# A sixteen-image network on one core: layer norm 4 moves to VectorE, outputs are spread over steps, and the prologue is reordered

### Which function is being tuned?

```python
x = x + depthwise3x3(_ln_c(x), sign(clip(w)))         # layer norm 1, 9 taps
t = to_tokens(x)
t = t + moe(_ln_t(t))      # layer norm 2; 4 experts, top 2; gelu(u @ w1 + b1) @ w2 + b2, weighed by gates
x = from_tokens(t)
x = x + window_ratio(_ln_c(x))                        # layer norm 3; box sums over 5 columns, 20 channels
t = to_tokens(x)
u = _ln_t(t)                                          # layer norm 4
h = gelu(quantize(u @ binarize(W1).T + b1))           # quantize scales by the maximum of a group
t = t + quantize(h @ binarize(W2).T + b2)             # of 3 images (5 groups; the 16th image gets 0)
def binarize(W):  # five groups of rows: sign(W - mean of the group); rows beyond them are zero
def quantize(x):  # per group: clip(x * 128 / (max(abs(x)) + 1e-5), -128 + 1e-5, 128 - 1e-5)
```

### What does the change do?

Layer norm 4: VectorE centres the image (`ln_centre`) behind the layer norm's statistics and multiplies it (`ln_apply`) at the step's end, both over 112x672 elements; ScalarE's seven instructions of 112x96 go. Outputs: a group's three images are scaled, clipped, added and stored one per step, in three steps. TensorE's order at the step's start: the gates' transpose, the expert bias and its neighbours come one chunk later. Prologue: four of the first image's nine taps become products of TensorE with diagonal matrices, added by VectorE; the binary weights' signs are taken by ScalarE with a bias behind the first image's padding and are transposed behind the convolution; the low part of w1 is computed by VectorE instead of GpSimd; TensorE runs products on zeros at the start and behind the convolution. The diff, cut:

```diff
-LN_ACT = (1, 4)
+LN_ACT = (1,)
+FIRST_TAPS = 5
+FIRST_REST = 2
...
+        def out_images(n, j, g, steady):
+            if not steady and n >= IMAGES:
+                return [(out_group(n, j, g, steady), i) for i in range(GROUP)]
+            if not steady and n < 1 + 2 * GROUP:
+                return []
+            return [(g - 3, 2) if j == 0 else (g - 2, j - 1)]
...
# TensorE
+            def keep_warm(count):
+                for i in range(count):
+                    mm(yp[1][0:CH, 0:448], warm[:, 0:CH], warm[:, :], start=True, stop=True)
...
+            def first_conv_products(h):
+                r0, r1 = HALF[h][0] * TILE_ROWS, HALF[h][1] * TILE_ROWS
+                for tap in range(FIRST_TAPS, TAPS):
+                    row, col = tap // 3, tap % 3
+                    last = mm(hp[h][0:CH, 0:hwidth(h)].rearrange("c (r w) -> c r w", w=SIDE), diag[:, tap - FIRST_TAPS, :],
+                              xpad[:, row + r0:row + r1, col:col + SIDE], start=(tap == FIRST_TAPS), stop=(tap == TAPS - 1))
+                last.then_inc(conv_rest_ready, 1)
...
                 chunks(0, 1)
+                if had_c:
+                    pe.wait_ge(y1_copied, 2 * HCH * d)
+                if doing_a:
+                    pe.wait_ge(ln_done[1], 2 * a + 1)
+                    to_channels(xn1, 0, aux[0], xn1T_ready)
+                chunks(1, 2)
                 if doing_m:
                     pe.wait_ge(gstack_steps, 2 * n + 2)
                     nc.tensor.transpose(aux[1][0:CH, 0:TP], gstack[:, :], ident[0:TP, 0:TP]).then_inc(gatesT_ready, 1)
-                if had_c:
-                    pe.wait_ge(y1_copied, 2 * HCH * d)
-                if doing_a:
-                    pe.wait_ge(ln_done[1], 2 * a + 1)
-                    to_channels(xn1, 0, aux[0], xn1T_ready)
-                chunks(1, 2)
                 if doing_a:
                     pe.wait_ge(ln_done[1], 2 * a + 2)
                     to_channels(xn1, 1, aux[2], xn1T_ready)
                 if not steady and n == -1:
-                    binary_signs()
+                    pe.wait_ge(groupsums_copied, 1)
+                    group_means()
+                    pe.wait_ge(diag_set, 1)
+                    pe.wait_ge(xpad_ready, 2)
+                    first_conv_products(0)
+                    first_conv_products(1)
+                chunks(2, 3)
                 if doing_m:
                     pe.wait_ge(gatesT_copied, n + 1)
                     if has_scale(n, j, steady):
                         spread_maxima(0, 128, g, aux[1][:, 384:512])
                     expert_bias(0, 1)
-                chunks(2, 3)
+                chunks(3, 4)
...
-                chunks(3, 4)
                 if doing_c:
-                    pe.wait_ge(ln_done[4], 2 * d + 1)
+                    pe.wait_ge(ln_done[4], d + 1)
                     to_channels(u2, 0, aux[0], u2T_ready)
                 chunks(4, 5)
                 if doing_c:
                     if doing_m:
                         pe.wait_ge(bias_added, 2 * n + 1)
-                    pe.wait_ge(ln_done[4], 2 * d + 2)
                     to_channels(u2, 1, aux[1], u2T_ready)
...
                     conv_to_tokens(1, 0)
+                    if not steady and n == -1:
+                        binary_signs()
+                        keep_warm(4)
...
+            pe.wait_ge(warm_set, 1)
+            keep_warm(9)
...
# ScalarE
-                if doing_c:
-                    ln_apply(4, x3[sd], u2, d, 0, 4)
                 chunks(0, 1)
+                if doing_a:
+                    pad(0, 0)
+                chunks(1, 2)
                 if doing_m:
                     act.wait_ge(gatesT_ready, n + 1)
                     nc.scalar.copy(gatesT[:, :], aux[1][0:CH, 0:TP]).then_inc(gatesT_copied, 1)
                 if doing_a:
-                    pad(0, 0)
-                chunks(1, 2)
-                if doing_a:
                     pad(1, 2)
...
-                if doing_c:
-                    ln_apply(4, x3[sd], u2, d, 4, TILES)
-                chunks(2, 4)
+                chunks(2, 3)
+                chunks(3, 4)
...
-                if has_out(n, j, steady) and doing_m:
-                    y2_scale(1)
+                if doing_m:
+                    for group, i in out_images(n, j, g, steady):
+                        if i < GROUP - 1:
+                            y2_scale(group, i)
...
# VectorE
-                if doing_a:
+                if not steady and n == -1:
+                    conv_taps(0, 0, FIRST_TAPS)
+                    dve.wait_ge(conv_steps, FIRST_TAPS)
+                    for h in range(2):
+                        dve.wait_ge(conv_rest_ready, h + 1)
+                        v.tensor_tensor(conv[:, hcols(h)], conv[:, hcols(h)], hp[h][0:CH, 0:hwidth(h)],
+                                        ALU.add).then_inc(conv_steps, FIRST_REST)
+                elif doing_a:
                     conv_taps(a, 0, 2)
...
                 if has_c(n + 1, steady):
                     dve.wait_ge(x3_ready, b + 1)
                     ln_stats(4, x3[sb_], b)
+                    if steady or b >= 1:
+                        dve.wait_ge(u2T_ready, 2 * b)
+                    ln_centre(4, x3[sb_], u2, b)
...
                 if doing_m:
                     add_expert(n, j, 6)
+                if has_c(n + 1, steady):
+                    ln_apply(4, u2, b)
...
-                if has_out(n, j, steady) and doing_a:
-                    group_out_shared(out_group(n, j, g, steady))
+                if doing_m:
+                    for group, i in out_images(n, j, g, steady):
+                        out_shared(group, i)
```

More of the change, by code:

```diff
@@ L254, in metaformer @@
         fw_loaded = sem("binary_weights_loaded")
+        w1_loaded = sem("w1_loaded")
         loaded = sem("weights_loaded")
         rows_set = sem("rows_set")
-        set_act, set_dve, set_pe, set_pool = (sem(f"setup_{e}") for e in ("act", "dve", "pe", "pool"))
+        warm_set = sem("warm_set")
+        u_rows_set = sem("u_rows_set")
+        tap_signs = sem("tap_signs")
+        diag_set = sem("diag_set")
+        signs_ready = sem("signs_ready")
+        signsT_ready = sem("signsT_ready")
+        signs_copied = sem("signs_copied")
+        w1h_set = sem("w1h_set")
+        w1l_set = sem("w1l_set")
+        gws_set = sem("gws_set")
+        means_ready = sem("means_ready")
+        conv_rest_ready = sem("conv_rest_ready")
+        b2_zeroed = sem("b2_zeroed")
+        rowsums_ready = sem("rowsums_ready")
+        groupsums_ready = sem("groupsums_ready")
+        groupsums_copied = sem("groupsums_copied")
+        group_means_ready = sem("group_means_ready")
+        bias_high_ready = sem("binary_bias_high_ready")
+        bias_low_ready = sem("binary_bias_low_ready")
         x_loaded = [sem(f"x_loaded{i}") for i in range(GROUP)]
@@ L367, in out_group @@
             return g - 1 if not steady and n == LAST + 2 else g - 2
+        def out_images(n, j, g, steady):
[4 more added lines that the diff above has]
+            return [(g - 3, 2) if j == 0 else (g - 2, j - 1)]
         def run_steps(eng, step):
-            for n in range(-1, 2 * GROUP - 1):
+            for n in range(-1, 3 * GROUP - 1):
                 step(n, n % GROUP, n // GROUP, False)
-            with eng.Fori(1, GROUPS - 1) as g:
+            with eng.Fori(2, GROUPS - 1) as g:
                 for j in range(GROUP - 1, 2 * GROUP - 1):
@@ L389, in step @@
                     sp.dma_start(tok[(j + 2) % GROUP][:, :, :], x_v[n + 2]).then_inc(x_loaded[(j + 2) % GROUP], 16)
[L390 to L394, removed]
+                for group, i in out_images(n, j, g, steady):
+                    sp.wait_ge(out_done[i], group + 1)
+                    sp.dma_start(out_v[group * GROUP + i], y2[i][:, :, :]).then_inc(y2_free[i], 16)
                 if not steady and n == IMAGES:
@@ L430, in _ @@
             mm = nc.tensor.matmul
[L433 to L444, removed]
+            def keep_warm(count):
+                for i in range(count):
+                    mm(yp[1][0:CH, 0:448], warm[:, 0:CH], warm[:, :], start=True, stop=True)
+            def group_sums():
+                for k in range(HCH):
+                    member = kst[:, C_SG1 + k * (GROUPS + 1):C_SG1 + (k + 1) * (GROUPS + 1)]
+                    mm(hp[2][0:GROUPS + 1, 0:1], member, rowsum1[:, k:k + 1], start=(k == 0), stop=(k == HCH - 1))
+                mm(hp[2][0:CH, 1:2], kst[0:CH, C_SG2:C_SG2 + CH], rowsum2[:, :], start=True, stop=True).then_inc(groupsums_ready, 1)
@@ L446, in binary_signs, with group_means @@
+            def group_means():
+                for o in range(HCH):
+                    last = mm(hp[2][:, 4 + o:5 + o], kst[0:GROUPS + 1, C_GS1 + o * 128:C_GS1 + (o + 1) * 128], groupsum1[:, :],
+                              start=True, stop=True)
+                last.then_inc(group_means_ready, 1)
             def binary_signs():
-                pe.wait_ge(set_pool, 2)
```

(82 more changed lines are left out.)

110 lines of the change are left out of this document (59 added, 51 removed).

### What did one profiled run look like?

The page is one execution under the profiler, slowest core; times in us unless marked ns, Lnnn a source line. Parts: engine busy times, 40 slices in busy tenths (PEclk is TensorE's granted clock), DMA queues, the critical chain, the costliest instruction groups (busy, mean ns, idle before and its releaser), DMA issues.

```text
span 854.8 us, 17974 instructions
## 1 busy us (share of the span) xinstructions
PE 766.6 (90%) x6299; PEld 733.2 (86%) x6299; DVE 696.8 (82%) x1775; ACT 550.9 (64%) x1435; POOL 185.1 (22%) x171
## 2 busy tenths in 40 slices
PE   2299999999899999999899999989999998999873
PEld 1199989999898989898798989879898997999773
DVE  4766888988989888888888888888888889856665
ACT  4065667676859586777658677665867767585640
POOL 7212131313131121303112030321203022210200
PEclk9999999999999999999899999989999999999786
DMA  6000000000000000000100000010000001000012
GB/s 141 0 1 2 1 15 2 15 2 15 1 16 1 16 1 2 15 2 17 44 16 1 2 15 1 18 44 14 4 2 16 1 16 43 2 1 1 1 43 58
DMA packets 29601, 13.00 MB, mean 15 GB/s; under 512 B 28893, under 2 KB 29374, under 8 KB 29503
## 3 DMA queue, kind: packets, MB, share of 16 engines
q1 hardware_dynamic: 29502, 11.74, 5.8%
HBM read 6.92 MB, written 4.82 MB: 14 GB/s over the span
## 4 chain that ended last, share of the span: by engine, by line
PE 65%; DVE 17%; ACT 8%; issue 5%; DMA 2%; POOL 1%; SPq 0%; DVEq 0%; ACTq 0%; POOLq 0%
PE yp L494 22%; PE hp L472 6%; PE aux L547 6%; PE hp L473 6%; PE hp L474 6%; PE aux L509 5%; PE aux L515 4%; DVE den L1132 3%; DVE conv L1013 3%; PE aux L463 2%; PE aux L541 2%; ACT u L837 2%; ACT xn L837 2%; PE aux L542 2%; DVE ln_st L976 2%
## 5 line engine op out<-in xcount | busy, mean ns | idle before, releaser
L494 PE MATMUL yp<-w2s,h 128*112 128x96 f32 x2688 | 325.7, 262 | 4.0 <-issue 2.8
L770 ACT ACTIVATE h<-hp 128x448 f32<-128x448 f32 (+1 forms) x384 | 191.9, 500 | 195.9 <-PE hp L474 192.3
L494 PEld LDWEIGHTS yp<-w2s,h 128*112 128x112 f32 x2688 | 307.4, 179 | 9.9 <-issue 3.5
L1353 POOL TENSOR_TENSOR ln_rstd<-ln_var,minus_half 112x7 f32<-112x7 f32 x63 | 113.3, 1799 | 422.9 <-DVE ln_var L990 422.8
L472 PE MATMUL hp<-uh,w1h 97*128 97x448 f32 (+1 forms) x384 | 165.1, 430 | 0.0
L1013 DVE SCALAR_TENSOR_TENSOR conv<-xpad,taps,conv 96x784 f32<-96x784 f32 x128 | 136.6, 1067 | 3.5
L473 PE MATMUL hp<-ul,w1h 97*128 97x448 f32 (+1 forms) x384 | 132.6, 345 | 0.0
L474 PE MATMUL hp<-uh,w1l 97*128 97x448 f32 (+1 forms) x384 | 132.2, 344 | 0.0
L781 ACT ACTIVATE part<-yp,gates 112x96 f32<-112x96 f32 x448 | 117.0, 346 | 0.6 <-PE yp L494 0.6
L1098 DVE TENSOR_TENSOR tok<-tok,part 112x384 f32<-112x384 f32 (+1 forms) x128 | 67.5, 527 | 50.0 <-ACT part L781 49.2
L474 PEld LDWEIGHTS hp<-uh,w1l 97*128 97x128 f32 x384 | 73.2, 191 | 3.3
(11 more groups left out here) (151 smaller groups left out, 1194.1 us busy)
## 6 DMA issues: line engine op xcount, KB each, us to landing
tok<-in_x_dram SPq DMA_DIRECT2D x16, 294.0 KB, 3.0
out_dram<-y SPq DMA_DIRECT2D x15, 294.0 KB, 3.3
w_raw<-in_L_ffn_w_dram SPq DMA_DIRECT2D x1, 576.0 KB
w2s<-in_L_ffn_w_dram SPq DMA_DIRECT2D x1, 576.0 KB
kst<-in_const_dram SPq DMA_DIRECT2D x1, 531.0 KB, 4.2
b_raw<-in_L_ffn_b_dram SPq DMA_DIRECT2D x21, 1.5 KB
out_dram<-x SPq DMA_DIRECT2D x1, 294.0 KB, 2.8
fw_raw<-in_L_ffn_W_dram SPq DMA_DIRECT2D x2, 144.0 KB
```

Of the source, the lines that this page charges most:

```text
L494: last = mm(yp[seg % 2][0:TP, i * CH:(i + 1) * CH], hbuf[k % 4][:, i * TP:(i + 1) * TP], w2s[:, e, c, :], start=(c == 0 and i == 0), stop= ...
L770: nc.scalar.activation(hbuf[k % 4][:, 0:wd], hp[k % 3][:, 0:wd], ACT.Gelu).then_inc(gelu_done, 1)
L1353: gp.tensor_tensor(rstd[k][:, :], var[k][:, :], minus_half[:, :], ALU.pow).then_inc(rstd_ready[k], 1)
```

### How long did it take before?

| what | before |
|---|---|
| time, median of 3 (lowest to highest) | 854.26 us (852.34 to 855.17) |
| the profiled execution: its time, its span | 856.54 us, 854.8 us |
| TensorE busy (matmul) | 766.6 us, 90% |
| VectorE busy | 696.8 us, 82% |
| ScalarE busy | 550.9 us, 64% |
| GpSimd busy | 185.1 us, 22% |
| one tap on VectorE (line 1013), mean of 128 | 1.067 us |
| four products of 96 columns (line 494) in the chain of waits | 0.77 us |
| TensorE's waits from 90 to 790 us, all rows added | 31.4 us |
| stretch 0 to 45 us: busy TensorE / VectorE / ScalarE | 11.96 / 27.81 / 10.55 us |
| stretch 315 to 360 us: the same | 43.57 / 38.90 / 31.77 us |
| stretch 405 to 450 us (with an output of a group): the same | 40.98 / 38.49 / 26.96 us |
| stretch 795 to 855 us: the same | 37.59 / 36.87 / 20.10 us |

### Did it help?

Faster: a run takes 3.8% less time than it did.

The changed kernel takes 821.39 us (median of 4, 819.69 to 821.94) where the kernel before, measured beside it, takes 853.3 us. The ratio is 0.9623, with a 95% interval of 0.9595 to 0.9652: 32 us less. The profiled execution has a span of 819.6 us against 854.8 us, 35.2 us less: the profile of the kernel before was taken of a run of 856.54 us, some 3 us above its median.

What follows compares the result with a forecast made beforehand. The prediction took TensorE to bound the kernel, busy 43.6 of 45 us, so only its waits, start and end could be won: 854 - 10 - 15 - 2 = 827 us, range 815 to 843 us.

Steps and rivals of the forecast that it cites:

- 10 us in the prologue: First convolution, a serial VectorE chain: moving four taps to TensorE, and copies and signs off the path, saves 10 us.
- 15 us in the steady steps: Step starts: TensorE's waits, about 31 us in all, were to halve as ScalarE's seven applications leave; 15 us.
- 2 us in the tail: Kernel's end: the last layer norm 4 on ScalarE, 2.50 us in the chain, done a step earlier; 2 us.
- the forecast's own parts: First convolution: five taps about 5 us, four on TensorE beside them estimated 6 us, two additions of about 0.5 us.
- named the outputs in half a sentence: Steady steps: outputs are spread over three steps instead of bunched into one; no size of their own given.
- The rival, 866 us: Steps' end: VectorE's 1.7 us delays TensorE in all 14 steps (24 us), outweighing 12 us gained; slower by over 0.3%: 0.03.

### Why was the prediction right, and where its terms were off?

The forecast was 827 us (815 to 843 us) by three terms: 10 us in the prologue, 15 us in the steady steps, 2 us in the tail. The time came out at 821.4 us, 32 us less than the 853.3 us of the kernel before, in the range and on the forecast side. The traces, whose spans differ by 35.2 us, have 13.6, 20.1 and 1.5 us in the three places. The two larger terms had the right mechanism and were too small; the third came out near its size in part by luck.

**Main cause.** The kernel got faster because TensorE starts sooner and then stands still less. The larger half is the new prologue: with it alone (and with the loop over groups that starts one group later) the kernel took 0.980 of the time before, 17 us less. The first product of the experts' second layer starts 13.6 us earlier, since the first image's convolution, all on VectorE before, is shared with TensorE and no longer runs beside GpSimd's work: from its first tap to the first product behind it, it takes 5.7 us in place of 15.2 us. The rest, 15 us, lies in the steady steps, where TensorE was idle for 32.6 us before and is idle for 15.9 us now (28.4 us with the new prologue alone). Bunching the outputs again cost 0.82% (7 us), giving layer norm 4 back to ScalarE 0.60% (5 us), and moving the gates' transpose back 0.14% (1 us, not clear of the measurement; its trace shows 2.6 us). All three together cost 1.74% (15 us). Within the prologue only one part was run alone, the low part of w1 on VectorE (3.7 us); the others are read from the timelines.

**The prologue, forecast at 10 us.** The forecast was that four of nine taps would go to TensorE, that GpSimd would no longer work beside the taps, and that the binary weights would no longer stand ahead of the first transpose. That is what the timelines show. The term was too small because the last of these was named without a price. The first tap started at 16.05 us before and starts at 12.76 us now, 3.3 us sooner, since the first image's transpose, which stood behind the centring of the binary weights until 13.89 us, starts at 10.52 us. From the first tap to the transpose back it took 15.2 us and takes 5.7 us; the forecast's own parts (15.2 us down to some 6 us, products of 6 us estimated and 5.51 us measured) gave that well. With the low part of w1 moved to VectorE alone, the kernel before lost 3.7 us, and the tap of 4.08 us that had lain under GpSimd's instruction took 2.26 us: the long tap was GpSimd's doing.

**The steady steps, forecast at 15 us as half of TensorE's waits.** Idle time of TensorE fell by 16.7 us (32.6 to 15.9 us), close to the forecast. What it left out is 3.4 us of busy time, by which the products are shorter now: in two of three output steps TensorE's idle time had been followed by a stretch at the lower of its two clock levels, 1.2 GHz (granted clock 0.78 and 0.88 in two stretches of 10 us), and the changed kernel has one such stretch more elsewhere. The forecast put ScalarE's seven applications of layer norm 4 first and named the outputs in half a sentence. In the new order the outputs weigh more, 7 us against 5 us. In the old order layer norm 4 alone was worth 7.9 us; the outputs were not spread alone there. The forecast did not name the wait on GpSimd's stack of the gates (4.2 us before). The gates' later place is what removed it: with the transpose one chunk earlier it is 9.7 us, and ScalarE's copy is in time either way.

**VectorE's added load.** The forecast said VectorE could hold 1.7 us more per image. It holds it (41.5 of 45 us busy), but not for nothing: TensorE's wait for layer norm 3 is now its largest, 5.9 us, and with layer norm 4 back on ScalarE that wait is 0.4 us (with the gates' transpose one chunk earlier it is 0.9 us, so VectorE's load alone does not set it). The rival, 866 us because VectorE would be late in every step, did not happen. In the kernel before, moving layer norm 4 alone made it 7.9 us faster, although the waits on VectorE's bias additions grew from 5.6 to 8.3 us.

**The tail, forecast at 2 us because ScalarE's 2.50 us leave the chain.** They leave it, but about half comes back, and the tail's 1.5 us are not shown to come from it: with layer norm 4 back on ScalarE the tail was 58.6 us long, against 58.9 us in the changed kernel and 60.4 us before. From the start of the last expert product to the second binary product it was 10.0 us before and is 8.8 us now; with layer norm 4 alone moved in the kernel before it was 7.5 us, and with the outputs bunched again in the changed kernel 7.5 us as well. The chain of waits of the changed kernel's tail shows what stands in the way now:

```profile
759.73 0.24 DVE tok L1170
...
760.10 0.85 DVE u L1068
760.95 1.75 DVE max L1235 x2
762.71 0.49 DVE y L1193
...
763.26 0.74 issue
764.00 1.03 DVE u2l L1148 x2
765.03 0.38 DVE tok L1170
```

Layer norm 4's product (`u`) and a spread output (`y`, whose second instruction has no row of its own here but fills most of the 0.74 us) now stand in VectorE's queue ahead of the low part. So the spreading that won most in the middle took some 1.3 us at the end.

### What carries over to other kernels?

When one engine is full, look not only at how busy the others are but at what stands in their queues just ahead of what the full engine waits for: seven small instructions on an engine that was 64% busy cost 5 to 8 us, because they stood ahead of one copy. Work that comes once in three steps is dearer than its sum when it falls into one step: spread it, and keep large GpSimd instructions off the times at which VectorE is on the path. When one wait is removed, look for the next in line (here GpSimd's stack, the bias additions, layer norm 3): when layer norm 4 alone moved from ScalarE to VectorE, 14.3 us of waits on ScalarE went and 6.3 us of waits on VectorE's and GpSimd's work came back.

### What did the runs show of the hardware?

- GpSimd's instructions hold up some of VectorE's. A tap of 1.04 us took 4.08 us under a GpSimd instruction of 4.20 us, and a scaling and an addition over 112x672 elements (each with one side of the clip) took 1.93 and 2.15 us under two GpSimd additions, against 0.49 to 0.58 us and 0.86 us without. The Trainium skill says the same ("GPSIMD Engine Reference", section 8, Key points): GpSimd shares its SBUF interfaces with VectorE, with contention for VectorE's instructions that have two inputs in SBUF or run in a two-port mode. This case's traces agree; the tap has two SBUF inputs, `xpad` and `conv`. Not all of VectorE's instructions are held up: seven for a layer norm's statistics, with one input each, took their usual 1.22 us under a GpSimd addition of 1.77 us.
- TensorE's stretches at 1.2 GHz in the middle piece follow idle time, and a stall can cost more than itself. Not every one does: the 4.0 us of idle time in the step 14 to 15 of the kernel before left the granted clock at 1.00. In the changed kernel one step, 10 to 11, takes 53.6 us although no output is bunched there. Its chain of waits, 515 to 545 us:

```profile
524.18 1.12 issue
525.30 0.72 PE yp L534 x5
526.02 2.25 issue
528.27 0.69 PE yp L534 x3
...
529.39 0.37 PE hp L513
...
535.24 0.20 PE hp L513
```

  TensorE stands for 3.4 us in the middle of a chunk with nothing to wait for that the profile shows, and the products behind it take 0.37 us in place of 0.20 us until about 535 us. The step is 7 us longer than a plain one, the largest single stall that is left. It lies where the loop over groups goes round, and all five kernels whose loop starts a group later have a step of 52.2 to 53.6 us there. In the three others the loop goes round twice, in the steps 7 to 8 (48.8 to 50.2 us) and 10 to 11 (48.0 to 49.6 us), with one such stall at each turn. That the jump is the cause was not tested.
- The products on zeros at the start brought TensorE to its faster level for a while: the first of them start 0.75 us apart, from 5.1 us on they start 0.37 us apart, and the convolution's products, 16 records of the same form, keep that pace (5.51 us). But from 24 to 34 us TensorE was at the lower level again. Granted clock and busy times of the changed kernel (same columns as before):

```profile
19.00:24.00 5.00, 3.87 (x17) 1.84 (x16) 4.02 (x16) 1.80 (x4) 1.93 (x1) 1.00 0.04 6
24.00:29.00 5.00, 2.73 (x16) 2.39 (x16) 4.15 (x13) 0.96 (x2) 0.03 (x1) 0.65 0.01 2
29.00:34.00 5.00, 5.00 (x19) 4.58 (x19) 4.62 (x19) 2.70 (x5) 3.50 (x4) 0.50 0.00 0
```

  The first hidden products follow each other at 0.37 us in both kernels, against 0.20 us later. In the kernel before the column of the granted clock reads 1.00 for them, as it does for the first products on zeros: ahead of the first fall that it shows, the pace of the products tells the level and this column does not. What the products on zeros were worth was not tested, as no run left them out.
